# A transformer-like kernel on eight cores: the first stage and the start of the layers in a new order, without PE's filler products

## What was changed

In stage 1 the four lists are written out in another order and `keep_busy` and all its calls go. Helpers that did several steps in one call (`project`, `blend`, `spread`) are split so that other work can stand between. In `layers` the passes n = -2, -1 and 0 of the loop are unrolled and put in another order on all four engines; from n = 1 on the loop is as before. DVE gets its own `rotate` and `scale_to_one`, and takes four rotations and two scalings from POOL. Some small clears move from DVE to POOL or into stage 2.

PE in stage 1 (the list after, up to the first layer norm of the channel mix):

```diff
-            def keep_busy(products):
-
-                for _ in range(products):
-                    pe.matmul(y_ps[:], shared.ident[:], w_kvr[:, 0, :], start=True, stop=True)
...
-            def project(c):
-
-                for j, (bank, read) in enumerate(((k_ps, lowed), (v_ps, kv_done), (r_ps, gated))):
-                    if c == 0:
-                        pe.wait_ge(blended, j + 1)
-                    else:
-                        if j == 1:
-                            keep_busy(2 if c == 1 else 3)
-                        pe.wait_ge(read, c)
...
+            def project(c, j):
...
-            for n in range(3):
-                partners(UP, n)
-
...
             pe.wait_ge(xa_tok, 1)
             for t in range(TILES):
                 turn = pe.transpose(v_ps[:, t * P:(t + 1) * P], z3[:, t, :], shared.ident[:])
             turn.then_inc(z_turned, 1)
+            partners(UP, 0)
+            lns.turn_back(pe, 2)
+            partners(UP, 1)
+            pe.wait_ge(kvr_in, 16)
+            project(0, 0)
+            project(0, 1)
+            project(0, 2)
+            project(1, 0)
+            project(1, 1)
+            project(1, 2)
+            project(2, 0)
+            partners(UP, 2)
+            project(2, 1)
+            project(2, 2)
+            project(3, 0)
+            project(3, 1)
+            partners(DOWN, 2)
             partners(UP, 3)
-            lns.turn_back(pe, 2)
+            pe.wait_ge(wo_in, 16)
+            add_out(0)
+            add_out(1)
+            project(3, 2)
             partners(UP, 4)
-
-            pe.wait_ge(kvr_in, 16)
-            pe.wait_ge(xa_out, 1)
-            project(0)
+            add_out(2)
             partners(UP, 5)
-            project(1)
-            partners(UP, 6)
-            project(2)
-            project(3)
-
-            pe.wait_ge(wo_in, 16)
-            for c in range(HCH):
-                keep_busy((0, 2, 5, 1)[c])
-                pe.wait_ge(out_done, c + 1)
-                mm = pe.matmul(o_ps[:], w_o[:, c, :], out_c[:, c, :], start=(c == 0), stop=(c == HCH - 1))
-            mm.then_inc(o_done, 1)
+            add_out(3)
+            partners(DOWN, 3)
             pe.wait_ge(xb_done, 1)
             lnf.turn_in(pe, 0, xb)
-            partners(DOWN, 2)
-            keep_busy(2)
+            partners(UP, 6)
+            partners(DOWN, 4)
             lnf.turn_back(pe, 0)
...
```

DVE in stage 1, up to the residual sum:

```diff
-            dve.wait_ge(ident_in, 16)
-            dve.tensor_copy(shared.identb[:], shared.ident[:]).then_inc(ident_b, 1)
             lns.normalise(dve, 0, rows, z1)
             dve.wait_ge(lns.hat_done, TILES)
             lns.statistics(dve, 1, z1)
             dve.wait_ge(vec_in, 16)
-            dve.tensor_scalar(rest[:], vec[:, C_MIX:C_MIX + 5], -1.0, 1.0, ALU.mult, ALU.add).then_inc(rest_done, 1)
-            stage(UP, 0)
+            dve.tensor_tensor(shared.down_bias[:], vec[:, C_CON:C_CON + 1], vec[:, C_DOWN_BIAS:C_DOWN_BIAS + 1], ALU.add).then_inc(biases, 1)
             lns.normalise(dve, 1, z1, z2)
             dve.wait_ge(lns.hat_done, 2 * TILES)
             dve.wait_ge(gb_in, 16)
             dve.tensor_tensor(z1[:], z2[:], row_gb[:, 0:1, :].to_broadcast([P, TILES, P]), ALU.mult).then_inc(scaled, 1)
             dve.wait_ge(scaled, 1)
             dve.tensor_tensor(z3[:], z1[:], row_gb[:, 1:2, :].to_broadcast([P, TILES, P]), ALU.add).then_inc(xa_tok, 1)
-            stage(UP, 1)
             dve.wait_ge(xa_tok, 1)
             lns.statistics(dve, 2, z3)
+            stage(DOWN, 0)
+            dve.wait_ge(vec_in, 16)
+            dve.tensor_scalar(rest[:], vec[:, C_MIX:C_MIX + 5], -1.0, 1.0, ALU.mult, ALU.add).then_inc(rest_done, 1)
+            lns.normalise(dve, 2, z3)
+            stage(UP, 0)
+            dve.wait_ge(time_exp, 3)
+            dve.tensor_scalar(doubled[:], timed[:, 1, :], 2.0, None, ALU.mult).then_inc(doubles, 1)
+            stage(DOWN, 1)
+            blend(xn, late, mixed_in, 0, 0, late_out, blended)
+            blend(xn, late, mixed_in, 1, 0, late_out, blended)
+            blend(xn, late, mixed_in, 2, 0, late_out, blended)
+            clamp_keys(0)
+            stage(UP, 1)
+            dve.wait_ge(time_exp, 3)
+            accumulate(0)
+            clamp_keys(1)
+            weigh(0)
+            invert(0)
+            accumulate(1)
             stage(UP, 2)
-            lns.normalise(dve, 2, z3)
+            weigh(1)
+            clamp_keys(2)
+            invert(1)
+            accumulate(2)
+            clamp_keys(3)
+            weigh(2)
+            invert(2)
+            accumulate(3)
+            weigh(3)
             stage(UP, 3)
-            blend(xn, late, mixed_in, 0, late_out, blended)
+            invert(3)
             stage(UP, 4)
-            dve.wait_ge(time_exp, 3)
-            clamp_keys(0)
+            stage(DOWN, 2)
             stage(UP, 5)
-            dve.tensor_scalar(doubled[:], timed[:, 1, :], 2.0, None, ALU.mult).then_inc(doubles, 1)
-            for c in range(HCH):
-                accumulate(c)
-                if c + 1 < HCH:
-                    clamp_keys(c + 1)
-                weigh(c)
-                invert(c)
+            dve.wait_ge(o_done, 1)
+            dve.wait_ge(xa_out, 1)
+            dve.tensor_tensor(xb[:], xa[:], o_ps[:], ALU.add).then_inc(xb_done, 1)
+            stage(DOWN, 3)
+            lnf.statistics(dve, 0)
             stage(UP, 6)
-            stage(DOWN, 0)
-            dve.wait_ge(o_done, 1)
-            dve.tensor_tensor(xb[:], xa[:], o_ps[:], ALU.add).then_inc(xb_done, 1)
-            stage(UP, 7)
-            lnf.statistics(dve, 0)
-            stage(DOWN, 1)
-            stage(UP, 8)
             lnf.normalise(dve, 0)
+            stage(DOWN, 4)
...
```

DVE and POOL at the start of the layers:

```diff
+            def rotate(m, w, j):
+                if not exists(m):
+                    return
+                for k in range(2):
+                    dve.wait_ge(weighed[w][k], m + 1)
+                if m >= 1:
+                    dve.wait_ge(scaled[w][j], m)
+                dve.tensor_tensor(cut(qka[:, w, :], j), cut(qkc[:, w, :], j), cut(qks[:, w, :], j),
+                                   ALU.add).then_inc(rotated[w][j], 1)
...
+            def scale_to_one(m, w, j):
+                if not exists(m):
+                    return
+                dve.wait_ge(rnorm[w], m + 1)
+                dve.wait_ge(rotated[w][j], m + 1)
+                if m >= 2:
+                    for k in range(2):
+                        dve.wait_ge(turned[w][k], m - 1)
+                dve.tensor_tensor(heads(qkr[:, m % 2, w, :])[:, :, j * HALF:(j + 1) * HALF], cut(qka[:, w, :], j),
+                                   rn[:, m % 2, w, :].unsqueeze(2).to_broadcast([P, HEADS, HALF]),
+                                   ALU.mult).then_inc(scaled[w][j], 1)
...
-                dve.memset(a[64:P, LEAD + 1:LEAD + 2], 0.0).then_inc(pads_done, 1)
+            dve.memset(x1[64:P, LEAD + 1:LEAD + 2], 0.0).then_inc(pads_done, 1)
             dve.memset(warm[:], 0.0).then_inc(pads_done, 1)
-            ln.normalise(dve, 0)
-
-            for h in range(2):
-                dve.memset(val[64 * h:64 * h + WIN, 0, 0, :], 0.0).then_inc(pads_done, 1)
             dve.memset(kT[:, :, 0:LEAD], 0.0).then_inc(kT_clear, 1)
             dve.wait_ge(const_in, 64)
-            for n in range(-2, STEPS // 2):
+            ln.statistics(dve, 0)
+            weigh(0, Q, 0)
+            weigh(0, Q, 1)
+            ln.normalise(dve, 0)
+            norm_sums(0, Q)
+            weigh(0, K, 0)
+            weigh(0, K, 1)
+            weigh(1, Q, 0)
+            norm_sums(0, K)
+            rotate(0, K, 0)
+            norm_sums(1, Q)
+            weigh(1, Q, 1)
+            scale_to_one(0, K, 0)
+            weigh(1, K, 0)
+            rotate(1, Q, 0)
+            weigh(1, K, 1)
+            rotate(1, Q, 1)
+            maxima(0, 0)
+            shift(0, 0)
...
+            rotate(3, K, 1)
...
+            scale_to_one(3, K, 0)
...
-            for n in range(-2, STEPS // 2):
+            for n in range(1, STEPS // 2):
...
+            for h in range(2):
+                pool.memset(val[64 * h:64 * h + WIN, 0, 0, :], 0.0).then_inc(pads_done, 1)
+            pool.wait_ge(pads_done, 4)
             ln.reciprocal_deviation(pool, 0)
-            for n in range(-2, STEPS // 2):
...
+            rotate(0, Q, 0)
+            rotate(0, Q, 1)
+            reciprocal_norms(0, Q)
+            scale_to_one(0, Q, 0)
+            scale_to_one(0, Q, 1)
+            reciprocal_norms(0, K)
+            rotate(0, K, 1)
+            scale_to_one(0, K, 1)
+            reciprocal_norms(1, Q)
+            scale_to_one(1, Q, 0)
+            scale_to_one(1, Q, 1)
+            rotate(1, K, 0)
+            rotate(1, K, 1)
+            reciprocal_norms(1, K)
...
```

More of the change, by code:

```diff
@@ L314, in partners @@
                 pe.wait_ge(fly_steps[k], HCH * n)
+                if k == DOWN and n == 2:
+                    pe.wait_ge(lowed, HCH)
                 swap = perm[:, stride_of[k](n), :]
```

(279 more changed lines are left out.)

168 lines of the change are left out of this document (125 added, 43 removed).

## The computation

```python
x = x + rwkv(layernorm(x))          # stage 1: time mix (scans over tokens), channel mix
x = x + butterfly_ffn(layernorm(x)) # stage 1: gelu between two 512-wide maps
x = x + causal_attention(layernorm(x))   # stage 2
x = x + layers(layernorm(x))             # stage 3

# rwkv, time mix (width 128, hidden 512, 512 tokens)
k = exp(minimum(xk @ Wk, 60)); v = xv @ Wv; r = xr @ Wr
wk, wkv = scan(k, k * v, decay, first)   # s = k + decay * s, along the tokens
x = x + (sigmoid(r) * (wkv / (wk + 1e-8))) @ Wo
# channel mix
x = x + sigmoid(xr @ Cr) + silu(xk @ Ck) @ Cv
# butterfly maps: 9 steps, each pairs index i with i ^ 2**step
h = gelu(butterfly(x @ W_exp + b_exp, up_weights) + up_bias)
y = butterfly(h, down_weights) @ W_con + b_con + down_bias

# layers, 6 of these; 16 heads of 64, windows of 32 tokens
q, k, v = split(shift_tokens(x) @ Wqkv)
q, k = rotate(l2norm(q) * q_scale), rotate(l2norm(k) * k_scale)
x = softmax(8 * q @ k_window.T + mask) @ v_window @ Wo + x
x = (a * gelu(gate)) @ W2 + b2 + x       # a, gate from layernorm(shift_tokens(x)) @ W1
```

## The kernel as it stood

| | |
|---|---|
| time, median of 3 (lowest to highest) | 685.5 us (681.97 to 686.09) |
| time of the profiled execution | 688.52 us |
| its span on the slowest core; the 8 cores | 686.7 us; 673.2 to 686.7 us |
| busy share: PE, DVE, ACT, POOL | 87%, 77%, 61%, 61% |
| stage 1, by DVE's last instruction of it | ends at 112.4 us |
| stage 2, by DVE's last addition of it | ends at 219.8 us |
| granted TensorE clock of the slowest core | 0.965 |

### Profiler output for the unedited kernel

The page is one execution under the profiler, slowest core; times in us unless marked ns, Lnnn a source line. Parts: engine busy times, 40 slices in busy tenths (PEclk is TensorE's granted clock), DMA queues, the critical chain, the costliest instruction groups (busy, mean ns, idle before and its releaser), DMA issues. The chain is left out here.

```text
span 686.7 us, 22269 instructions; the slowest of 8 cores (673.2 to 686.7 us)
## 1 busy us (share of the span) xinstructions
PE 599.7 (87%) x8506; PEld 387.3 (56%) x8506; DVE 529.1 (77%) x1145; ACT 420.6 (61%) x903; POOL 419.6 (61%) x335
## 2 busy tenths in 40 slices
PE   1786787999996769999999899899989998999875
PEld 0432233675654236767575666576756665666664
DVE  2799644778884767898988697888989898889832
ACT  1552465888884346676766476666676666667641
POOL 1013100133131699889899788998998799888901
PEclk9999799999999779999999999999999999999987
DMA  8930002000000211315141424242423433222300
GB/s 196 314 121 1 0 0 85 3 1 2 2 0 1 54 45 52 78 50 168 51 130 41 144 63 126 64 144 74 113 78 89 130 76 114 57 72 51 83 4 9
DMA packets 24296, 49.59 MB, mean 72 GB/s; under 512 B 4800, under 2 KB 8640, under 8 KB 23296
## 3 DMA queue, kind: packets, MB, share of 16 engines
q1 hardware_dynamic: 23232, 47.11, 24.0%
q10 hardware_dynamic: 960, 1.06, 0.6%
HBM read 22.85 MB, written 0.26 MB: 34 GB/s over the span
## 5 line engine op out<-in xcount | busy, mean ns | idle before, releaser
L2027 POOL TENSOR_TENSOR lay_rn<-lay_n2c,all_minus_half 128x16 f32<-128x16 f32 x48 | 139.7, 2910 | 23.0 <-DVE lay_n2c L1835 21.8
L2036 POOL TENSOR_TENSOR lay_qka<-lay_qkc,lay_qks 128x512 f32<-128x512 f32 x96 | 121.1, 1273 | 23.3 <-DVE lay_qks L1819 23.2
L1385 PE MATMUL lay_b<-all_w_qkv,all_x 128*128 128x512 f32 x192 | 100.0, 634 | 9.5 <-DVE lay_val L1961 3.8
L2047 POOL TENSOR_TENSOR all_w_heads<-lay_qka,lay_rn 128x512 f32<-128x512 f32 x96 | 98.6, 1047 | 0.0
L1654 ACT ACTIVATE lay_sq<-lay_b 128x512 f32<-128x512 f32 x96 | 57.6, 602 | 34.0 <-DVE lay_qks L1819 30.7
L1819 DVE TENSOR_TENSOR lay_qkc<-lay_b,tab_cos 128x512 f32<-128x512 f32 x96 | 65.7, 684 | 8.0 <-POOL lay_qka L2036 3.7
L1438 PE MATMUL lay_b<-all_ident,all_w_heads 128*128 128x128 f32 x384 | 54.8, 283 | 17.5 <-POOL all_w_heads L2047 17.5
L1438 PEld LDWEIGHTS lay_b<-all_ident,all_w_heads 128*128 128x128 f32 x384 | 46.8, 146 | 35.5 <-POOL all_w_heads L2047 24.3
L1819 DVE TENSOR_TENSOR lay_qks<-lay_b,tab_sin 128x512 f32<-128x512 f32 x96 | 65.4, 681 | 0.0
L1829 DVE TENSOR_REDUCE lay_n<-lay_sq 128x16 f32<-128x1024 f32 x48 | 57.9, 1206 | 8.9 <-ACT lay_sq L1654 8.6
L1202 POOL TENSOR_TENSOR cau_probs<-cau_probs,cau_rtotal 128x128 f32<-128x128 f32 (+1 forms) x32 | 18.9, 612 | 70.2 <-DVE cau_rtotal L1140 70.2
(11 more groups left out here) (225 smaller groups left out, 1276.3 us busy)
## 6 DMA issues: line engine op xcount, KB each, us to landing
lay_val<-lay_v_tok SPq DMA_DIRECT2D x144, 128.0 KB, 2.4
all_w_qkv<-w_qkv SPq DMA_DIRECT2D x6, 1536.0 KB, 6.9
lay_val<-lay_v_tok SPq DMA_DIRECT2D x94, 64.0 KB, 2.0
all_w_o<-w_o SPq DMA_DIRECT2D x6, 512.0 KB, 4.4
all_w_heads<-w_heads SPq DMA_DIRECT2D x1, 2048.0 KB, 12.2
all_w<-w SPq DMA_DIRECT2D x6, 341.0 KB, 4.1
all_w<-w SPq DMA_DIRECT2D x6, 192.0 KB, 4.7
rwkv_w_kvr<-w_kvr SPq DMA_DIRECT2D x1, 768.0 KB, 14.5
```

What stands on the lines that cost most here:

```text
L1385: pe.matmul(ps[PROJ[w][m % 2][j]][:], x0[:, at:at + P], w_qkv[:, l % 2, c0:c0 + BANK], start=True, stop=True).then_inc(proj[w][j], 1)
L2027: pool.tensor_tensor(rn[:, m % 2, w, :], n2c[:, m % 2, w, :], shared.minus_half[:, 0:HEADS], ALU.pow).then_inc(rnorm[w], 1)
L2036: pool.tensor_tensor(cut(qka[:, w, :], j), cut(qkc[:, w, :], j), cut(qks[:, w, :], j), ALU.add).then_inc(rotated[w][j], 1)
L2047: pool.tensor_tensor(heads(qkr[:, m % 2, w, :])[:, :, j * HALF:(j + 1) * HALF], cut(qka[:, w, :], j), rn[:, m % 2, w, :].unsqueeze(2).to_b ...
```

## Expected

The prediction took DVE's reciprocals and scans to set the pace at 40 to 60 us of the first stage, and read POOL as full in the ramp. Its terms summed as 685.5 - 3.5 - 8 = 674 us, range 664 to 684.

## On the chip

The kernel now needs 2.5% less time.

| | before | after |
|---|---|---|
| time, median | 685.01 us | 667.37 us |
| lowest to highest | 681.97 to 686.09 | 667.01 to 668.87 |
| span of the profiled execution, slowest core | 686.7 us | 665.0 us |

The ratio is 0.9754, with a 95% interval of 0.9719 to 0.9789: 17.6 us less, where 11 had been forecast.

What follows compares the result with a forecast made beforehand.

Steps and rivals of the forecast that it cites:

- 3.5 of them in the first stage: First stage: net of an earlier first product, one step inside the scans and a lower clock, 3 to 4 us less.
- An earlier first product of key and value: First stage, ahead of the scans: fewer butterfly steps and waits bring that product 6 to 8 us earlier.
- One step inside the scans, at 1.1 us: First stage: one butterfly step now lies inside DVE's scans and costs about 1.1 us.
- The lower clock gives back 3 to 4 us behind the scans: First stage, layer norm, 17 wide products and readers: PE's lower clock without extra products costs 3 to 4 us.
- The strongest way to the other side: First stage: PE at half clock to its end, stage 15 us later, 693 us; slower by over 1% given 0.08.
- About 8 us from the ramp: Start of the layers: work moved off POOL, earlier projections and clears taken off DVE, net about 8 us less.
- 7.2 us for six pieces moved from POOL to DVE: Ramp: four rotations and two scalings leave full POOL for DVE, 5.1 + 2.1 = 7.2 us off POOL.
- 1 to 2 for earlier projections and clears: Ramp: earlier projections and small clears taken off DVE add 1 to 2 us of gain.
- Nothing after the ramp: Behind the ramp: order is kept, so earlier losses or gains reach the end almost whole; no term of its own.

## Afterwards

### Why the prediction was right in direction and too small

The forecast was 674 us, in a range of 664 to 684; the kernel took 667.37. Direction and range held, the sum did not: 11 us less were forecast, 3.5 of them in the first stage and 8 at the start of the layers, and 17.6 were measured. The first stage alone gave 8.6, and the new start of the layers on top of it 9.0, with what the loop behind it gains. The term that was too small is that of the first stage.

**The main cause.** In the first stage the steps that fold the butterflies' weights stand later against the main chain, four in place of six ahead of its first product of key and value, and the main chain waits less; the stage shortens from 107.9 to 99.8 us (medians of the cores): 8.8 us shorter ahead of that product, 4.7 us longer from there to the residual sum of the time mix, 4.6 us shorter behind it. Put alone into the kernel before, the new first stage brought the time from 685.0 to 676.4 us. It is the order and not the removal of the filler products (21 products that PE made only to stay busy): taking only them out of the kernel before gave a ratio of 1.0036. The second cause is the start of the layers: from the end of stage 2 to the unchanged loop it takes 84.5 us in place of 91.0.

**An earlier first product of key and value: right, and somewhat small.** 6 to 8 us were forecast, 8.8 measured (35.0 to 26.2 us). Ahead of it two steps of the UP butterfly and two of DOWN stand in place of six of UP, 2.2 us less work for DVE, and most of the rest is waits of DVE for PE and ACT that fell away, such as the one of 3.32 us for a swap: from 14 us to that product DVE is idle for 8.4 us in the trace of the kernel before (core 3) and for 2.4 in that of the kernel after (core 0).

**One step inside the scans, at 1.1 us: too small.** From that product to the residual sum the kernel now takes 4.7 us more. Five steps lie there in place of two, about 3 us more; the forecast counted one. About 1.6 us more are two scans at 1.77 and 2.22 us in place of 1.2, while a multiplication of POOL ran beside them (see the last section).

**The lower clock gives back 3 to 4 us behind the scans: this step failed, as it left the order out.** The clock did fall, to 0.76, 0.86 and 0.83 on core 0 in the three stretches from 40 to 100 us, where core 3 of the kernel before had 1.00, 0.80 and 0.95. But the chain from the residual sum to the end of the stage became 4.6 us shorter, 34.7 us in place of 39.3, and the forecast had no term for that. With the filler products put back into the new order, and the clock at 1.00 from 60 to 100 us, the chain took 34.7 us as well. With only the fillers taken out of the kernel before it took 38.8 us. So nearly all of the 4.6 us come from the order behind the scans. The clock does have a price, on some cores: in the kernel after the chain takes 36.0 and 36.2 us on the two cores whose clock is low in the last products (0.76 and 0.69 from 90 to 100 us), and 33.5 and 33.3 us on two that have 1.00 there. That is up to 2.9 us, near the 3 to 4 forecast. That the medians with and without the fillers are the same, 34.7 us, is a balance of this price and of the fillers' own time.

The sum of this stage was also added up high. Its terms, 6 to 8 less, 1.1 more and 3 to 4 more, make 1 to 4 us less, and "3 to 4" stood at the upper end of that.

What could go behind the scans stands in the trace of the kernel before. On core 3 there:

```profile
78.11 3.62 PE L335 MATMUL rwkv_y<-rwkv_w_kvr,all_ident 128*128 128x512 f32 x4
81.52 0.88 PE L136 MATMUL rwkv_up<-all_ident,rwkvf_ln_hat 128*128 128x128 f32 x4
...
82.44 0.78 ACT L442 ACTIVATE rwkv_xn_c<-rwkv_up,rwkv_vec 128x512 f32<-128x512 f32 x1 [4.95 <-PE rwkv_up L136]
83.26 1.34 ACT L447 ACTIVATE rwkv_late_c<-rwkv_xn_c,rwkv_rest 128x512 f32<-128x512 f32 x2
...
87.32 1.28 ACT L478 ACT_TABLE_LOAD   x1
```

The layer norm's way back stands behind two fillers that take 3.62 us at the low clock, ACT waits 4.95 us for it (3.55 on core 4), and the load of a function table, 1.28 us, lies on ACT right ahead of its activations of the up products. After the change (core 0) ACT loads its table before the layer norm comes back:

```profile
66.75 1.28 ACT L490 ACT_TABLE_LOAD   x1
...
71.74 0.78 ACT L452 ACTIVATE rwkv_xn_c<-rwkv_up,rwkv_vec 128x512 f32<-128x512 f32 x1 [2.32 <-PE rwkv_up L136]
```

and the down products are taken one by one between the up products. The fillers are the smallest part of this: with only them taken out of the kernel before, ACT waits 2.23 us (core 2) and the chain is 0.5 us shorter. How the rest divides between the table, the down products and the other moves wasn't measured.

**The strongest way to the other side, a half clock to the end of the first stage and 693 us: did not happen.** PE did not stay at the half clock: it fell in parts of the stage only, and from the residual sum on that cost at most 2.9 us between cores of one run. It also cost stage 2 1.3 us at its start, which the forecast hadn't in its sum, but only on the cores whose clock is low from 105 to 110 us: five of eight in the first trace of the kernel after, three of eight in the second.

**About 8 us from the ramp: nearly right in sum, partly by luck.** The forecast had 7.2 us for six pieces moved from POOL to DVE and 1 to 2 for earlier projections and clears. Measured 6.5: the first weighing of the layers comes 4.6 us sooner after the end of stage 2, and the ramp, from there to the 22nd weighing, is 1.9 shorter. With the six pieces back on POOL the ramp took 4.0 us more, so the move is worth 4.0 and not 7.2, and the new order alone makes the ramp 2 us longer, from a start 4.6 us earlier. One term was too large and the other too small. POOL was busy for the whole of 240 to 260 us in the kernel before, yet for 18.29 us of 254 to 274; a stretch of 20 us was read as if it stood for 84.

**Nothing after the ramp: missed by 3 us.** The loop from the 22nd weighing on has the same lists, and took 369.9 us in place of 372.8, and 370.1 when run again; single cores lie up to 4 us from these medians. All three kernels with filler products take 372.6 to 372.9 us: the one before, the one with only the ramp changed, and the one after with the fillers put back. Without fillers the old ramp gives 371.7 (only the first stage changed) and 371.9 (only the fillers taken out), and the new ramp 369.8 to 370.1. So the fillers matter here, though they stand over 200 us earlier, and why is open. The loss lies mainly in other passes of the loop each time: in the third in the kernel before (36.9 us in place of 35.5), in the sixth where only the fillers are gone (37.4 in place of 36.1), in the first two where the fillers are back. In that last kernel PE stands still inside the first pass of the loop for 1.95 us with no releaser:

```profile
305.40 0.45 PE L1518 MATMUL lay_b<-lay_kT,lay_qT 64*32 64x64 f32 x30 [1.95 <-issue]
```

The kernel after has no such row there; its first two passes take 34.6 and 36.1 us, and with the fillers back they take 36.1 to 36.6 and 37.0 to 37.3. The two kernels differ only by the 42 instructions of the fillers, the last of them over 200 us earlier. That the code of PE came late is a guess that no run here tests.

### What to carry to other kernels

Side work that is threaded through a main chain (here the folding of weights) should stand behind the chain's next step in every list, and not ahead of it: each step costs its own 1.1 us, and also the wait for the two other engines that it needs. Products that only keep a clock up have to be judged by the end of the chain that they stand in, not by the clock, and on every core: here they brought it back to 1.00 from 60 to 100 us, the chain took the same 34.7 us by the median, and cores between 33.3 and 36.2 us all came to 34.7. And before a move off a full engine is counted at its whole duration, look at that engine over all of the stretch: 6.8 us off POOL were worth 4.0. Two windows at the same times in two traces hold other work once an earlier stage has become shorter; set them at the same distance from an instruction that both kernels have.

### What the runs showed of the hardware

DVE and POOL block each other, depending on what each of them does. In the kernel after, core 0, POOL in the first stage:

```profile
44.07 1.27 POOL L737 TENSOR_TENSOR rwkv_numer<-rwkv_wkv,rwkv_gate 128x512 f32<-128x512 f32 x1 [10.08 <-ACT rwkv_gate L485]
45.30 2.18 POOL L742 TENSOR_TENSOR rwkv_out_c<-rwkv_numer,rwkv_inverse 128x512 f32<-128x512 f32 x1
```

DVE's scan at 44.65 takes 1.77 us, POOL's multiplication at 45.30 takes 2.18 in place of 1.26 and ends at 47.48, and DVE's next scan at 46.34 takes 2.22 in place of 1.20: each seems to wait until the other is done. Before the change the same multiplication lay beside a reciprocal of DVE, at 50.92 us, and both kept their times (1.28 and 3.35 us). In the ramp it shows again: a scaling on DVE takes 1.74 us beside a rotation of POOL, where the other one takes 0.68 (the kernel after, core 0):

```profile
225.96 1.25 POOL L2349 TENSOR_TENSOR lay_qka<-lay_qkc,lay_qks 128x512 f32<-128x512 f32 x1
226.03 1.74 DVE L2058 TENSOR_TENSOR all_w_heads<-lay_qka,lay_rn 128x512 f32<-128x512 f32 x1 [0.16 <-POOL lay_rn L2340]
```

The Trainium skill's page "SBUF — State Buffer", section "SBUF: two separate sides", says that a VectorE instruction with two SBUF inputs and a GpSimd instruction take turns on one pair of ports, each for its whole length. The traces agree for POOL's instructions of 128x512 elements: the scans and the scaling read two tensors from SBUF, the reciprocal reads one. They do not agree for POOL's power of 128x16 elements. A rotation on DVE, which reads two tensors from SBUF as well, keeps its 0.67 us in the middle of one, and so does a second at 230.69 us:

```profile
228.64 2.91 POOL L2340 TENSOR_TENSOR lay_rn<-lay_n2c,all_minus_half 128x16 f32<-128x16 f32 x1
228.89 0.67 DVE L2047 TENSOR_TENSOR lay_qka<-lay_qkc,lay_qks 128x512 f32<-128x512 f32 x1
```

So the 2.91 us of that power are not all time in which DVE is kept out. Where DVE's rotation began first, at 222.56 us, the power that began at 222.72 took 3.27 us in place of 2.91.

A rotation on DVE took 0.68 us and on POOL 1.27, so for the four moved rotations DVE was also the better choice by duration alone.
